# GpSimd's row passes of a transformer tail, cut into pieces of 256 columns

### What is the reference?

```python
def activation_quant(x):
    scale = 127.0 / jnp.clip(jnp.max(jnp.abs(x), axis=-1, keepdims=True), EPS, None)
    return jnp.clip(jnp.round(x * scale), -128.0, 127.0) / scale

def bitlinear(x, w, b):
    xq = activation_quant(x)
    wq = weight_quant(w)
    return jnp.einsum('bsd,fd->bsf', xq, wq) + b
...
h = bitlinear(x, w1, b1)                 # 256 -> 1024
h = jax.nn.gelu(h, approximate=False)
h = layernorm(h, gamma, beta)            # (h - mean) * rsqrt(var + eps) * gamma + beta
return bitlinear(h, w2, b2)              # 1024 -> 256
...
x = x + jnp.tanh(g_xattn[1]) * _L1_xattn_ref(_layernorm(x, axis=-1), ctx_2048, ...)
x = x + jnp.tanh(g_ffn[1]) * _L1_ffn_ref(_layernorm(x, axis=-1), ...)
```

### What was edited?

Gamma and beta on GpSimd become four operations of 256 columns each; each beta piece waits for its gamma piece. The addition of b2 becomes two operations, one for each token tile. The counts that VectorE waits for follow. VectorE's own instructions, TensorE's and ScalarE's stay as they are.

```diff
--- before.py
+++ after.py
@@ -1251,6 +1251,8 @@
     HCH = F // BANK
     CH = ST * HCH
     RING = 3
+    PIECES = 4
+    PCOLS = F // PIECES
 
     def bank(i, n=BANK):
         return ps[:, i * BANK:i * BANK + n]
@@ -1698,14 +1700,14 @@
                                       ).then_inc(z_done[n], 1)
 
                 def shift_h(b, n):
-                    dve.wait_ge(gam_done[n], b + 1)
+                    dve.wait_ge(gam_done[n], PIECES * b + PIECES)
                     if b == 0:
                         dve.wait_ge(rows_in[2], 16)
                     dve.tensor_tensor(hz[n][:, :], hz[n][:, :], bet_bc[:, :], ALU.add).then_inc(bet_done[n], 1)
 
                 def limit_h(b, n):
                     step = 4 * b
-                    dve.wait_ge(bet_done[n], b + 1)
+                    dve.wait_ge(bet_done[n], (b + 1) * (PIECES if n == 0 else 1))
                     dve.tensor_reduce(hmax[n][:, :], hz[n][:, :], AX.X, ALU.max, apply_absolute_value=True).then_inc(h_step[n], 1)
                     dve.wait_ge(h_step[n], step + 1)
                     dve.tensor_scalar(hmax[n][:, :], hmax[n][:, :], Q_EPS, 1.0 / 127.0, ALU.max, ALU.mult).then_inc(h_step[n], 1)
@@ -1715,7 +1717,7 @@
 
                 def add_feed(b, n):
                     dve.wait_ge(y_ready[n], b + 1)
-                    dve.wait_ge(xb_done, b + 1)
+                    dve.wait_ge(xb_done, ST * b + n + 1)
                     dve.scalar_tensor_tensor(x_tile(b, n), y_bank, hdq[n][:, 0:1], x_tile(b, n), ALU.mult, ALU.add
                                              ).then_inc(x4_done, 1)
 
@@ -1794,8 +1796,8 @@
 
                 def add_bias(b):
                     pool.wait_ge(f_step, 6 * b + 2)
-                    pool.tensor_tensor(x_all[:, b * ST:(b + 1) * ST, :], x_all[:, b * ST:(b + 1) * ST, :],
-                                       w["b2_bc"][:, :].unsqueeze(1).to_broadcast([P, ST, D]), ALU.add).then_inc(xb_done, 1)
+                    for n in range(ST):
+                        pool.tensor_tensor(x_tile(b, n), x_tile(b, n), w["b2_bc"][:, :], ALU.add).then_inc(xb_done, 1)
 
                 def hidden_scale(b, n):
                     pool.wait_ge(squared[n], b + 1)
@@ -1808,13 +1810,17 @@
                     pool.wait_ge(z_done[n], b + 1)
                     if b == 0:
                         pool.wait_ge(rows_in[1], 16)
-                    pool.tensor_tensor(hz[n][:, :], hz[n][:, :], gam_bc[:, :], ALU.mult).then_inc(gam_done[n], 1)
+                    for c in range(0, F, PCOLS):
+                        r = slice(c, c + PCOLS)
+                        pool.tensor_tensor(hz[n][:, r], hz[n][:, r], gam_bc[:, r], ALU.mult).then_inc(gam_done[n], 1)
 
                 def beta_h(b, n):
-                    pool.wait_ge(gam_done[n], b + 1)
                     if b == 0:
                         pool.wait_ge(rows_in[2], 16)
-                    pool.tensor_tensor(hz[n][:, :], hz[n][:, :], bet_bc[:, :], ALU.add).then_inc(bet_done[n], 1)
+                    for i, c in enumerate(range(0, F, PCOLS)):
+                        r = slice(c, c + PCOLS)
+                        pool.wait_ge(gam_done[n], PIECES * b + i + 1)
+                        pool.tensor_tensor(hz[n][:, r], hz[n][:, r], bet_bc[:, r], ALU.add).then_inc(bet_done[n], 1)
 
                 for i in range(STEPS):
                     if live(i - 2):
```

### Where does the old version spend its time?

One profiled execution on the slowest core, in us unless ns is written; L12 is line 12 of the kernel. 1 busy time (PEld: TensorE's weight loads), 2 busy tenths in 40 slices (PEclk: granted clock), 3 DMA queues, 4 the chain that ended last, 5 costly groups with the idle time before them and its releaser, 6 DMA issues. The chain is left out here.

```text
span 1535.6 us, 25815 instructions
## 1 busy us (share of the span) xinstructions
PE 1365.9 (89%) x9850; PEld 974.2 (63%) x9850; DVE 1010.7 (66%) x1781; ACT 835.1 (54%) x1168; POOL 498.0 (32%) x470
## 2 busy tenths in 40 slices
PE   3999999999999999999995579999899999776665
PEld 3747558466485574764842568888688888544542
DVE  4497695876967958768576644444446464579995
ACT  3494783955938749468394233334233333247876
POOL 1031121211321113122101234545345454435555
PEclk9999999999999999999998589999999999887885
DMA  7845908539177194590830555252522524100000
GB/s 213 282 159 183 320 12 298 198 105 336 65 222 283 52 303 151 165 337 5 276 137 1 172 151 143 72 143 72 143 73 72 142 73 113 41 1 8 7 14 28
DMA packets 113283, 213.88 MB, mean 139 GB/s; under 512 B 43736, under 2 KB 82656, under 8 KB 111136
## 3 DMA queue, kind: packets, MB, share of 16 engines
q1 hardware_dynamic: 112256, 209.92, 43.3%
q0 software_dynamic: 928, 2.62, 0.6%
HBM read 147.20 MB, written 65.31 MB: 138 GB/s over the span
## 5 line engine op out<-in xcount | busy, mean ns | idle before, releaser
L572 ACT ACTIVATE probs<-ps 128x1024 f32<-128x1024 f32 (+1 forms) x416 | 413.9, 1027 | 33.1 <-PE ps L464 33.1
L719 DVE TENSOR_SCALAR probs<-probs,prob_max 128x1024 f32<-128x1024 f32 (+1 forms) x416 | 337.3, 825 | 68.5 <-ACT probs L572 62.7
L479 PE MATMUL ps<-probs,vaug 128*32 128x256 f32 (+1 forms) x3328 | 264.2, 391 | 8.9 <-DVE probs L719 8.6
L1196 DVE TENSOR_TENSOR hu<-sg,wb 128x512 f32<-128x512 f32 x96 | 99.3, 1035 | 203.7 <-ACT sg L1069 195.0
L464 PEld LDWEIGHTS ps<-qstk,kstk 64*128 64x128 f32 (+1 forms) x1664 | 120.1, 180 | 165.1 <-ACT probs L572 116.1
L464 PE MATMUL ps<-qstk,kstk 64*128 64x256 f32 (+1 forms) x1664 | 205.4, 326 | 2.5 <-ACT probs L572 2.5
L1241 POOL TENSOR_TENSOR h_lo<-hw,h_hi 128x512 fp32r<-128x512 f32 x96 | 125.4, 1307 | 223.6 <-ACT h_hi L1071 223.6
L1071 ACT CAST h_hi<-hw 128x512 fp32r<-128x512 f32 x96 | 59.6, 621 | 199.9 <-DVE hw L1200 199.9
L540 ACT ACTIVATE ek<-ps 128x256 f32<-128x256 f32 (+1 forms) x104 | 39.8, 383 | 161.7 <-PE ps L384 161.7
L987 PE MATMUL ps<-whi_d,h_hi 128*128 128x256 f32 x392 | 111.9, 286 | 6.3 <-POOL h_lo L1241 6.3
L479 PEld LDWEIGHTS ps<-probs,vaug 128*32 128x32 f32 (+1 forms) x3328 | 66.3, 108 | 72.1 <-DVE probs L719 21.9
(11 more groups left out here) (231 smaller groups left out, 2809.5 us busy)
## 6 DMA issues: line engine op xcount, KB each, us to landing
kstk<-kparts SPq DMA_DIRECT2D x16, 3202.0 KB, 11.8
kparts<-kpart SPq DMA_DIRECT2D x64, 400.5 KB, 5.5
kparts<-kpart SPq DMA_DIRECT2D x64, 400.0 KB, 5.9
wb<-wT_rows SPq DMA_DIRECT2D x34, 384.0 KB, 4.9
ctxT_raw<-ctxT SPq DMA_DIRECT2D x16, 800.5 KB, 8.3
ctx<-ctx SPq DMA_DIRECT2D x8, 1536.0 KB
wb<-wT_rows SPq DMA_DIRECT2D x34, 256.0 KB, 4.6
qstk<-qparts SPq DMA_DIRECT2D x16, 512.0 KB, 4.6
```

The source lines that it names most:

```text
L479: mm = pe.matmul(ps[32 * j:32 * j + 32, c:c + S], vaug[0:n, t, h * VW:h * VW + 32], probs[0:n, u % PROBS, COL[j]:COL[j] + S], start=(t == ...
L572: act.activation(probs[0:n, u % PROBS, :], ps[0:n, c:c + 2 * BANK], ACT.Exp).then_inc(exp_done, 1)
L719: dve.tensor_scalar(probs[0:n, u % PROBS, :], probs[0:n, u % PROBS, :], PROB_MIN, w["prob_max"][0:n, c:c + 1], ALU.max, ALU.min).then_inc( ...
L1196: dve.tensor_tensor(hu[:, :], sg[:, s % 2, :], wb[p][:, s // 2, (s % 2) * BLK:(s % 2 + 1) * BLK], ALU.mult).then_inc(weighted, 1)
```

### What were the times without the change?

| | us |
|---|---|
| time, median of 3 | 1539.23 |
| time of the profiled execution | 1537.55 |
| span of the profiled execution | 1535.6 |
| PE busy | 1365.9 (89%) |
| DVE busy | 1010.7 (66%) |
| ACT busy | 835.1 (54%) |
| POOL busy | 498.0 (32%) |

### Faster or slower?

Run time went down by 0.72%.

The changed kernel takes 1527.45 us (median of 4 runs, 1526.22 to 1528.95), the kernel before 1538.42 us in the same runs. The ratio is 0.9928, with a 95% interval of 0.9911 to 0.9946: 11.0 us faster. The profiled execution has a span of 1524.5 us instead of 1535.6 us.

What follows compares the result with a forecast made beforehand. The prediction took VectorE to bound the last stage, with two operations held up by GpSimd. Gains of 5 us (t_phi) and 3 us (yn), less 2 us at the end, made 6 us gained, to 1533 us, range 1526 to 1540 us.

Steps and rivals of the forecast that it cites:

- VectorE is let in between two pieces: On VectorE beside GpSimd's gamma: VectorE gets in after a piece of about 0.72 us instead of waiting for the whole pass.
- The rival: GpSimd's next piece keeps the port, VectorE waits for all four: 0.55 us more per collision, about 1548 us; slower: chance 0.17.
- t_phi, 5 us forecast: VectorE's t_phi, held by a gamma pass: waits about 0.55 us instead of 1.45 us, 0.8 us gained in 6 or 7 iterations.
- yn, 3 us forecast: From gamma's start to VectorE's beta addition: 4.65 us becomes about 4.2 us, 0.5 us gained in each of six iterations.
- The last iterations, 2 us lost: At the end, where VectorE waits for gamma and beta: three passes of 0.55 us more, about 2 us lost.

### Why was the prediction right, and where its sum was too small?

**The main cause.** GpSimd's whole gamma pass over the first token tile held up VectorE's t_phi, the operation for which TensorE's attention waits; in pieces it holds it up for one piece at most. t_phi took 2.00 to 2.39 us in the six iterations in which the two met and takes 0.77 to 1.07 us now, 7.0 us less over its eight operations. The pass over the second token tile did the same to yn, the pair of tensor_scalars that normalise the feed-forward's input, and its part of the stage became 4.25 us shorter. With the first of these passes cut and nothing else, the kernel took 1526.97 us beside 1538.56 us, as much as the whole change gains (1527.45 beside 1538.42 us); about 7 us of that are t_phi's own, and the rest came where TensorE's clock counts (below). The same meetings avoided without any pieces, by starting the whole passes behind yn and t_phi, gave 1525.64 us. Beta and b2 cut alone gave 1538.58 us, nothing.

**VectorE is let in between two pieces: right.** yn begins 0.06 us after a piece and takes 0.82 us, 0.41 us alone and 2.45 us at a whole pass. The rival, that GpSimd's next piece would follow without a gap for VectorE and make the kernel 1548 us long, did not occur. The Trainium skill says, under "SBUF — State Buffer", section "Who interferes with whom", that VectorE and GpSimd share a port pair and that "Whoever issues first gets the shared pair for the whole instruction"; it counts a two-port tensor_scalar and an operation with two SBUF inputs among those that contend. The traces agree: the tensor_scalars yn and amax and t_phi with its two SBUF inputs are held up, while the 1024-column maximum keeps its 1.21 us and reads of PSUM keep theirs beside a gamma pass. The reverse shows too: the gamma piece behind t_phi took 1.18 us instead of 0.73 us.

**t_phi, 5 us forecast: too small.** The prediction took 0.8 us in each of 6 or 7 iterations, from one iteration in which t_phi comes 0.89 us into the pass. Its own waits, 1.45 us before and 0.55 us after, differ by 0.9 us. Four iterations are like that one and gained 0.94 us each. In two more t_phi comes 0.50 us into the pass; it took 2.39 us there and takes 0.78 us now, 1.6 us gained each. The sum is 7.0 us.

**yn, 3 us forecast: the wait was the wrong one, and the term too small.** The prediction let VectorE's addition of beta wait for the gamma pass, drawn out from 2.9 us to 4.2 us by four yn operations that step in between (0.35 to 0.41 us each, which would make 4.3 us or more). In the trace the addition does not wait for gamma: the four pieces are done 2.89 us after gamma's start, hardly longer than four beta pieces without yn (2.78 us), and the addition begins at 3.80 us. Before the change gamma was done at 2.36 us and the addition began at 4.65 us. What sets its start is VectorE's own row of operations. In it the yn pair became 1.21 us shorter and the small amax operation 0.37 us longer, as it now meets a piece: about 0.85 us gained. Five iterations gained that much, 4.25 us.

**The last iterations, 2 us lost: nearly right.** From the last statistics to the end the stage takes 46.5 us instead of 45.2 us, 1.3 us.

**Left out: TensorE's clock.** The prediction had VectorE work almost without a gap and gave TensorE's speed no term. But in the six middle iterations TensorE waits for t_phi idle (24.7 us in sum before, 17.6 us after), and in the windows of 4.5 us behind that wait its clock stood at 0.50 to 0.54 before, mostly its lower level. With the wait filled by 20 matmuls whose results nothing uses, the clock was 1.00 there, the attention took 1.09 us instead of 2.18 us, and the part of the iteration in which VectorE waits for TensorE became 3.0 us shorter in sum; the time of that kernel, 1536.71 us beside 1538.3 us, is no proven gain, as the filler was in the way elsewhere.

The clock also goes with the fact that the two cuts don't add up. Gamma of the first token tile cut alone gave 11.6 us and gamma of the second alone 6.0 us, 17.6 us together, and with both cut and nothing else the gain was 12.2 us. The first alone had the clock back sooner (0.59 and 0.62 in the 4.5 us behind t_phi), and so had the second alone (0.62). With both cut it is at 0.50, and the part of the iteration that waits for TensorE is 17.9 us in sum, against 15.5 and 14.9 us with one cut and 17.5 us before. That the clock is the reason is concluded from these windows and from the filled wait; no run changed the clock alone in the kernels with a cut. In the first of the six iterations the change did raise the clock, from 0.81 to 1.00, and that iteration became 3.0 us shorter, of which t_phi's own part is 1.6 us.

In all, the direction, the range (1526 to 1540 us) and the main mechanism, a VectorE operation held until GpSimd's instruction ends, held, and the forecast of 6 us was 5 us short: 2.0 us in t_phi, 1.25 us in yn, 0.7 us in the last iterations. The rest is 0.5 us by which the stage began earlier, and some 0.6 us where TensorE's speed counts: about 1.4 us gained in the first of the six iterations and about 0.8 us given back in the five others. Why the clock comes back later with both cuts stays open. The length of the idle wait for t_phi does not explain it: it is 17.7 us in sum with the first tile's pass cut alone and 17.6 us with both.

### What carries over to other kernels?

When a VectorE operation takes several times what its twin of the same shape takes, and ends right behind a GpSimd instruction, the two met: look which of the two the next engine waits for, and make the GpSimd instruction short there, or start it behind the VectorE operation. One cut at the right pass was worth as much as all of them here; cutting beta and b2, whose passes held up nothing that mattered, brought nothing. If a whole pass is moved instead, look which operation it meets next, as even one of 128x2 elements then waits for all of it.

### What did the runs show of the hardware that was not expected?

- A VectorE tensor_scalar of 128x2 elements waits for GpSimd's instruction like a large one: 0.17 us alone, 0.54 us behind a 256-column piece, 1.77 us behind a whole pass. One of 128x1 did not: neg_mean took 0.14 us in the middle of a beta pass.
- Two short VectorE operations cost GpSimd almost nothing (0.78 and 0.77 us for the two pieces that start beside them, instead of 0.73 us), one of 512 columns with two SBUF inputs cost it 0.45 us.
- TensorE's clock behind an idle wait of the same length can differ: behind a wait of 3.5 us for t_phi it stood at 0.59 to 0.62 over the next 4.5 us with one gamma pass cut, and at 0.50 with both.
